# Mixed values of a 16-head attention: 32x32 matmuls of one sequence and two heads, in place of matmuls against a block-diagonal buffer of shares

### What is the reference?

```python
x = x + depool_block(layernorm(x), ctx)
a = layernorm(x)
xn = rmsnorm(a) * norm_w
q, k, v = (heads(xn @ W.T + b) for W, b in ((Wq, bq), (Wk, bk), (Wv, bv)))   # (64, 16, 32, 16)
scores = einsum('bhqd,bhkd->bhqk', q, k) * 16 ** -0.5      # causal, within a sequence of 32
out = einsum('bhqk,bhkd->bhqd', softmax(scores), v)        # the mixed values
x = x + xn + (out @ Wo.T + bo)
x = experts(layernorm(x))                                  # 8 experts, 256 tokens each
```

### What was edited?

- The shares are no longer copied to a block-diagonal buffer, nor the values to a padded one. TensorE takes the transposed shares `ST` and the values `VB` as they are: one 32x32 matmul for each sequence and each pair of heads. Each gives both heads' values with both heads' shares, and half of that is not wanted.
- ScalarE copies the result out with a mask by head in four activations (`head_parts`), and GpSimd adds the two parts into `AT`.
- Mixed values take two halves, two sequences each, with the output projection's two chunks of tile n-3 put one ahead of each half, and TensorE waits for the first half's end before it goes on.
- The values go to a ring of four buffers (so the loop has steps of four), the router's columns to a tensor of their own. `XA` gets two buffers. The two memsets on GpSimd go.

```diff
-                step(n, n % 2)
+                step(n, n)
...
+            def values_out(t):
+                pool.wait_ge(parts_ready, t + 1)
+                if later(t, 1):
+                    pool.wait_ge(o_done, t)
+                nc.gpsimd.tensor_tensor(AT[:, :, :].rearrange("p c q -> p (c q)"), head_parts[:, 0, :], head_parts[:, 1, :], ALU.add).then_inc(at_ready, 1)
             def step(n, j):
+                if live(n - 3):
+                    values_out(n - 3)
                 if live(n):
                     spread(n, j)
...
-            def normed(t):
-                if later(t, 1):
-                    act.wait_ge(xat_done, t)
-                    act.wait_ge(xw_step, 2 * t - 1)
+            def normed(t, j):
+                if later(t, 2):
+                    act.wait_ge(xat_done, t - 1)
+                    act.wait_ge(xw_step, 2 * t - 3)
...
-                nc.scalar.activation(V[:, t, :], bank[3][:, 0:D + NX], ACT.Copy).then_inc(v_ready, 1)
-            def padded(t):
...
+                nc.scalar.activation(VB[:, j, :], bank[3][:, 0:D], ACT.Copy)
+                nc.scalar.activation(token_part[:, t, :], bank[3][:, D:D + NX], ACT.Copy).then_inc(v_ready, 1)
...
-            def weights(t):
...
-                for b in range(BT):
-                    own = slice(b * S, (b + 1) * S)
-                    last = nc.scalar.activation(Ebd[own, :, b, :], ST[own, :, :], ACT.Copy)
-                last.then_inc(e_ready, 1)
             def outputs(t):
                 act.wait_ge(pv_done, t + 1)
                 if later(t, 1):
-                    act.wait_ge(o_done, t)
-                nc.scalar.activation(AT[:, :, :], bank[6][:, 0:D].rearrange("p (c q) -> p c q", c=DC), ACT.Copy).then_inc(at_ready, 1)
+                    act.wait_ge(at_ready, t)
+                for k in range(2):
+                    by_head = bank[5 + k][:, 0:2 * D // 2].rearrange("p (c b r q) -> p c b r q", c=DC, b=2, r=2)
+                    for r in range(2):
+                        to = head_parts[:, r, :].rearrange("p (c b k q) -> p c b k q", c=DC, b=2, k=2)[:, :, :, k, :]
+                        last = nc.scalar.activation(to, by_head[:, :, :, r, :], ACT.Copy, scale=f32c("in_half")[:, r:r + 1])
+                last.then_inc(parts_ready, 1)
...
                 if later(t, 1):
-                    dve.wait_ge(e_ready, t)
+                    dve.wait_ge(pv_done, t)
...
-            def mixed(t):
...
-                for c in range(DC):
-                    for r in range(2):
-                        for a in range(BT):
-                            pair = c * BT + a
-                            last = nc.tensor.matmul(bank[6][a * S:(a + 1) * S, c * P:(c + 1) * P], VP[:, pair, r, :, :].rearrange("p a d -> p (a d)"),
-                                                    Ebd[:, 2 * pair + r, :, :].rearrange("p b q -> p (b q)"), start=r == 0, stop=r == 1)
-                last.then_inc(pv_done, 1)
+            def mixed_inputs(t):
+                if later(t, 1):
+                    pe.wait_ge(parts_ready, t)
+                pe.wait_ge(v_ready, t + 1)
+                pe.wait_ge(st_ready, t + 1)
+            def mixed(t, j, half):
+                for c in range(DC):
+                    for a in range(BT):
+                        for k in range(2):
+                            b, pair = 2 * half + k, c * BT + a
+                            own = slice(b * S, (b + 1) * S)
+                            last = nc.tensor.matmul(bank[5 + k][a * S:(a + 1) * S, (c * 2 + half) * 2 * S:(c * 2 + half + 1) * 2 * S],
+                                                    VB[own, j, pair * S:(pair + 1) * S],
+                                                    ST[own, 2 * pair:2 * pair + 2, :].rearrange("p r q -> p (r q)"), start=True, stop=True)
+                last.then_inc(pv_done if half else pv_half, 1)
...
-                if live(n - 3):
-                    output(n - 3)
                 if live(n - 2):
-                    mixed(n - 2)
+                    mixed_inputs(n - 2)
+                for half in range(2):
+                    if half and live(n - 2):
+                        pe.wait_ge(pv_half, n - 1)
+                    if live(n - 3):
+                        output(n - 3, half)
+                    if live(n - 2):
+                        mixed(n - 2, (j + 2) % 4, half)
```

More of the change, by code:

```diff
@@ L62, in constants @@
         ("half", np.where((p[:, None] % S) // HD == np.arange(2)[None, :], SCALE, 0.0)),
+        ("in_half", (p[:, None] % S) // HD == np.arange(2)[None, :]),
         ("digits", np.broadcast_to(digits.reshape(1, -1), (P, digits.size))),
@@ L166, in perceiver @@
         w_o = sb("w_o", [P, DC, D + NE])
-        XA = sb("XA", [P, D])
+        XA = sb("XA", [P, 2, D])
         XW = sb("XW", [P, D])
@@ L170, in perceiver @@
         XTl = sb("XTl", [P, DC, P], F32R)
-        QK, QKT0, KE, VP, SC, ST, QKT1 = (X[:, t:t + n, :].rearrange("p t d -> p (t d)")
-                                          for t, n in ((0, 2), (2, 2), (4, 2), (6, 2), (8, 2), (10, 2), (12, 2)))
+        QK, QKT0, KE, SC, ST, QKT1 = (X[:, t:t + n, :].rearrange("p t d -> p (t d)")
+                                      for t, n in ((0, 2), (2, 2), (4, 2), (8, 2), (10, 2), (12, 2)))
         QKT = [b.rearrange("p (a b s) -> p a b s", a=2, b=NP) for b in (QKT0, QKT1)]
         KE = KE.rearrange("p (n h s) -> p n h s", n=NP, h=2)
-        VP = VP.rearrange("p (n a r d) -> p n a r d", n=NP, a=2, r=2)
         SC = SC.rearrange("p (h s) -> p h s", h=NH)
         ST = ST.rearrange("p (h s) -> p h s", h=NH)
-        V = sb("V", [P, NT, D + NX])
+        V = sb("V", [P, NT, D])
+        VB = sb("VB", [P, 4, D])
+        token_part = sb("token_part", [P, NT, NX])
         V_flat = V[:, :, :].rearrange("p t d -> p (t d)")
@@ L185, in perceiver @@
         ssum = sb("ssum", [P, NH])
-        Ebd = sb("Ebd", [P, NH, BT, S])
+        head_parts = sb("head_parts", [P, 2, D])
         bv_all = sb("bv_all", [P, DC, P])
@@ L288, in perceiver @@
         watt_ready = sem("watt_ready")
-        zeroed = sem("zeroed")
         stat1_ready = sem("stat1_ready")
@@ L304, in perceiver @@
         v_ready = sem("v_ready")
-        vp_ready = sem("vp_ready")
         bv_ready = sem("bv_ready")
@@ L311, in perceiver @@
         st_ready = sem("st_ready")
-        e_ready = sem("e_ready")
+        parts_ready = sem("parts_ready")
         ex_ready = sem("ex_ready")
         share_step = sem("share_step")
+        pv_half = sem("pv_half")
         pv_done = sem("pv_done")
@@ L340, in perceiver @@
         logit_bias = sem("logit_bias")
-        values_used = sem("values_used")
         exp_in = sem("exp_in")
@@ L400, in attention_steps @@
             for n in range(4):
-                step(n, n % 2)
[L402 to L406, removed]
+                step(n, n)
+            with eng.Fori(1, NT // 4 - 1) as i:
+                for j in range(4):
+                    step(4 * i + j, j)
+            for n in range(NT - 4, NT + 4):
+                step(n, n % 4)
         def live(t):
@@ L462, in _ @@
                 sp.dma_start(x2_tiles[:, t, :], RES[:, t, 0:D]).then_inc(s_rows, 16)
-            sp.wait_ge(vp_ready, NT)
-            sp.wait_ge(values_used, 1)
+            sp.wait_ge(wl_ready, DC)
             for j in range(2):
@@ L477, in _ @@
         def _(pool):
-            nc.gpsimd.memset(Ebd[:, :, :, :], 0.0).then_inc(zeroed, 1)
             pool.wait_ge(s_bf16, 16)
@@ L531, in _, with residual @@
             pool.wait_ge(xh_ready, NT)
-            nc.gpsimd.memset(VP[:, :, :, :, :], 0.0).then_inc(zeroed, 1)
             pool.wait_ge(s_late, 16)
-            def residual(t):
+            def residual(t, j):
                 pool.wait_ge(xa_ready, t + 1)
-                nc.gpsimd.tensor_tensor(XW[:, :], XA[:, :], row("norm_w"), ALU.mult).then_inc(xw_step, 1)
+                nc.gpsimd.tensor_tensor(XW[:, :], XA[:, j, :], row("norm_w"), ALU.mult).then_inc(xw_step, 1)
                 pool.wait_ge(xw_step, 2 * t + 1)
@@ L549, in spread @@
                 pool.wait_ge(qkt_ready, t + 1)
-                nc.gpsimd.tensor_tensor(KE[:, :, :, :], QKT[j][:, 1, :, :].unsqueeze(2).broadcast_to([P, NP, 2, S]),
+                nc.gpsimd.tensor_tensor(KE[:, :, :, :], QKT[j % 2][:, 1, :, :].unsqueeze(2).broadcast_to([P, NP, 2, S]),
                                         f32c("half").unsqueeze(1).unsqueeze(3).broadcast_to([P, NP, 2, S]), ALU.mult).then_inc(ke_ready, 1)
             pool.wait_ge(bo_ready, 1)
-            residual(0)
+            residual(0, 0)
+            def values_out(t):
[3 more added lines that the diff above has]
+                nc.gpsimd.tensor_tensor(AT[:, :, :].rearrange("p c q -> p (c q)"), head_parts[:, 0, :], head_parts[:, 1, :], ALU.add).then_inc(at_ready, 1)
             def step(n, j):
+                if live(n - 3):
+                    values_out(n - 3)
                 if live(n):
@@ L559, in step @@
                 if live(n + 1):
```

(110 more changed lines are left out.)

### What did one profiled run look like?

How to read it: one execution, slowest core, us unless ns; L and a number is a source line. 1 busy time by engine, 2 the same in 40 slices (tenths; PEclk the granted TensorE clock), 3 DMA queues, 4 the chain that set the end, 5 groups by cost and what they waited for, 6 DMA issues and landing times.

```text
span 370.4 us, 8928 instructions
## 1 busy us (share of the span) xinstructions
PE 268.8 (73%) x3025; PEld 226.4 (61%) x3041; DVE 257.6 (70%) x688; ACT 189.6 (51%) x395; POOL 217.2 (59%) x199
## 2 busy tenths in 40 slices
PE   0557697657989899898640112599999998999891
PEld 0334465446767677676420000599999897999891
DVE  4997557947889989898748777654757748674530
ACT  0476435116686877867524000346847556584650
POOL 6996349334354554634007950334989898988753
PEclk9988699968999999999955555559999999999996
DMA  8990000630001010110117230104272756726222
GB/s 241 363 385 30 1 1 2 218 124 2 30 30 57 28 57 28 51 36 32 58 57 227 58 113 0 30 28 143 30 257 35 252 108 192 256 40 200 28 30 28
DMA packets 24922, 35.98 MB, mean 97 GB/s; under 512 B 2113, under 2 KB 19521, under 8 KB 24769
## 3 DMA queue, kind: packets, MB, share of 16 engines
q1 hardware_dynamic: 21824, 31.45, 24.9%
q0 software_dynamic: 3072, 4.20, 6.6%
HBM read 29.35 MB, written 6.29 MB: 96 GB/s over the span
## 4 chain that ended last, share of the span: by engine, by line
PE 55%; DVE 21%; issue 12%; POOL 5%; DMA 2%; ACT 1%; DVEq 1%; SPq 0%; ACTq 0%; POOLq 0%
PE bank L1553 10%; PE bank L1393 10%; PE bank L1545 7%; PE bank L1427 5%; PE bank L1404 5%; PE bank L1418 5%; DVE CTX L1141 4%; PE bank L1319 4%; PE bank L1500 3%; DVE CTX L1267 2%; POOL W2l L594 2%; POOL out L624 2%; DMA X<-in_x 2%; PE bank L1327 1%; PE bank L1310 1%
## 5 line engine op out<-in xcount | busy, mean ns | idle before, releaser
L550 POOL TENSOR_TENSOR X<-X,cf 128x512 f32<-128x512 f32 x16 | 16.6, 1039 | 55.9 <-DVE X L1024 45.5
L594 POOL TENSOR_TENSOR W2l<-V,W2h 128x1024 fp32r<-128x1024 f32 x16 | 42.1, 2632 | 1.0 <-ACT W2h L787 1.0
L732 ACT ACTIVATE Ebd<-X 32x512 f32<-32x512 f32 x64 | 40.0, 624 | 3.9 <-DVE X L1049 3.3
L624 POOL DMA_INDIRECT out<-CTX,IDX x16 | 32.8, 2051 | 13.3 <-DVE CTX L1267 11.2
L1545 PE MATMUL bank<-XETf,CTX 128*128 128x256 f32 x128 | 39.9, 394 | 0.0
L1545 PE MATMUL bank<-rounded,W1h 128*128 128x256 f32 x128 | 38.8, 385 | 0.0
L1553 PE MATMUL bank<-W2h,rounded 128*128 128x256 f32 x128 | 37.1, 290 | 1.8 <-POOL W2l L594 1.0
L1553 PE MATMUL bank<-W2l,rounded 128*128 128x256 f32 x128 | 36.0, 282 | 0.0
L1553 PE MATMUL bank<-W2h,HMl 128*128 128x256 f32 x128 | 36.0, 281 | 0.0
L1393 PE MATMUL bank<-rounded,XTh 128*128 128x512 f32 (+1 forms) x128 | 31.0, 366 | 4.4 <-ACT XTh L705 2.8
L1253 DVE TENSOR_TENSOR HMl<-bank,rounded 128x512 fp32r<-128x512 f32 x32 | 22.0, 690 | 17.1 <-ACT rounded L798 16.4
(11 more groups left out here) (209 smaller groups left out, 794.9 us busy)
## 6 DMA issues: line engine op xcount, KB each, us to landing
CTX<-in_w SPq DMA_DIRECT2D x16, 512.0 KB, 6.7
V<-in_w SPq DMA_DIRECT2D x8, 1024.0 KB, 5.6
CTX<-in_ctx SPq DMA_DIRECT2D x4, 1024.0 KB, 12.5
X<-in_x SPq DMA_DIRECT2D x4, 512.0 KB, 7.2
out<-RES SPq DMA_DIRECT2D x16, 128.0 KB, 1.7
x<-RES SPq DMA_DIRECT2D x16, 128.0 KB, 1.8
CTX<-in_b SPq DMA_DIRECT2D x1, 1024.0 KB, 8.8
V<-in_w_qkv SPq DMA_DIRECT2D x1, 768.0 KB, 13.3
```

The costliest lines, as they stand in the source:

```text
L594: nc.gpsimd.tensor_tensor(W2l[:, f, :], W2[:, j, f, :], W2h[:, f, :].bitcast(F32), ALU.subtract).then_inc(w2l_ready, 1)
L624: nc.gpsimd.indirect_dma_start(out[:, :], bass.IndirectOffsetOnAxis(ap=IDX[:, e, h:h + 1], axis=0), Y[:, j, h, :], None, compute_op=ALU.ad ...
L732: last = nc.scalar.activation(Ebd[own, :, b, :], ST[own, :, :], ACT.Copy)
```

### What were the times without the change?

| What | Value |
|---|---|
| Time, median of 3 runs | 372.67 us (372.28 to 375.13) |
| The profiled execution | 372.3 us; its span in the trace 370.4 us |
| Busy over the span | TensorE 73%, VectorE 70%, ScalarE 51%, GpSimd 59% |
| Chain that ended last, by engine | TensorE 55%, VectorE 21%, issue 12%, GpSimd 5% |
| From 133 to 146 us, busy | TensorE 11.71 of 13.00 us, VectorE 11.72, ScalarE 9.74, GpSimd 6.39; granted TensorE clock 1.00 |
| From 182 to 190 us, busy | TensorE 5.22 of 8.00 us, ScalarE 3.67; granted TensorE clock 0.59 |

### What was predicted before the run?

The prediction took two about equally long loops, TensorE's and the softmax's, to bound the 6.48 us attention step. 372.7 us plus 1.5 in steady steps minus 2.5 at the attention's end gave 371.7 us, range 367.5 to 381.

### Faster or slower?

New time over old: 1.0062, so slower.

| | Before | Changed |
|---|---|---|
| Time, median (20 runs each) | 372.04 us (370.55 to 375.13) | 374.16 us (373.12 to 376.71) |
| Ratio to the kernel before | | 1.0062, 95% interval 1.0040 to 1.0084 |
| The profiled execution | 372.3 us, span 370.4 us | 373.73 us, span 371.9 us |
| Busy: TensorE, VectorE, ScalarE, GpSimd | 268.8, 257.6, 189.6, 217.2 us | 272.2, 258.4, 157.4, 229.7 us |

A forecast was written before the change was run, and what follows sets the result against it.

The forecast's parts named there:

- within 1%: Whole kernel: time stays within 1% of the kernel before; chance 0.52, against 0.22 for faster and 0.26 for slower.
- the sum: Whole kernel: 372.7 us, plus 1.5 for the steady steps, minus 2.5 at the attention's end, gives 371.7 us.
- The end of the attention gives 2 to 3 us back: Last tile, nothing overlapping: about 3.5 us of copies go, 1.3 us of longer copies, add and halves come.
- The steady steps don't gain from the copies that go: Steady steps: removing 3.1 us of ScalarE copies a step buys nothing; the softmax loop, left unchanged, is as long.
- TensorE adds 0 to 0.2 us a step, 1.5 us in all: Steady steps: 2.7 us between scores and next tile, against the other loop's 2.6; about +1.5 us over 14 steps.
- The mixed values take 1.1 us on TensorE, as the scores: TensorE, each step: as many instructions of the same shape as the scores, so about 1.1 us, as before.
- the way to 387 us: Strongest opposing case, mixed values: two tiles run at a time, 2.2 us, steps 1.2 us longer; no chance of its own.
- Two more changes between large and small tiles, 0.15 to 0.2 us each: TensorE, each step: two added switches of tile size, estimated at 0.15 to 0.2 us each, beside a new wait.

### Why was the prediction wrong, point by point?

The forecast was 371.7 us, 1 us under the 372.67 us then known, in a range of 367.5 to 381. The kernel took 374.16 us, inside the range but on the other side of the 372.04 us of the kernel before: ratio 1.0062 (1.0040 to 1.0084). That it stayed within 1%, as was held likeliest, is in part luck. By the traces the end of the attention came out 4.7 us worse than the 2.5 us of gain in the sum, while the steady steps cost 0.9 us less than the 1.5 us in it, and 1.2 us fell away in stretches that the sum had no term for.

**The main cause.** After the last tile's queries, keys and values nothing hides a wait any more. That stretch, the drain, runs from the last XTh to the last residual add: 25.14 us in the changed kernel, 22.96 us before. The removal of the block-diagonal copies does help this stretch (below), but the change also put TensorE's wait for tile n-2's shares ahead of the output projection of tile n-3. So an operation whose input is ready waits for one that isn't, and VectorE, which works in order, holds the next softmax back behind the residual add. With the projection put first in the last steps only, the stretch took 22.09 us and the kernel 371.95 us (ratio 0.9981). With that wait alone added to the kernel before, its stretch went from 22.96 to 25.88 us and its time to 375.91 us (ratio 1.0089, against 372.55 us beside it).

**The second cause, of two thirds of its size.** Four masked copies and an add on GpSimd stand between mixed values and projection, where one copy stood: 2.10 us against 0.49 us for the last tile. With one plain copy in their place for the last three tiles (mask, second bank and add left out) the stretch took 23.14 us. With both causes away it took 19.02 us and the kernel 368.15 us (ratio 0.9881). That is 3.94 us less than the stretch before the change: so much is gained where the block-diagonal copies go, and the two causes together take 6.12 us. The two runs with one plain copy leave out work that the result needs, so they show the size of the costs and are no kernels to use.

The steps of the prediction:

- *The end of the attention gives 2 to 3 us back* (3.5 us of copies go, 1.3 us come; that leaves 2.2 us, and the sum took 2.5). This is the step that failed: the end cost 2.2 us. The copies did go, worth some 3.9 us, but the order of the projection, 3.05 us, was no term of the sum at all, and masked copies, add and halves together were sized at 1.3 us, where copies and add alone measured 1.6 us on the last tile, and another 0.45 us by slowing VectorE's multiplication for tile 14. The diff shows the new order plainly, but the prediction priced halves and waits in the steady steps, where the shares are long there, and not at the end.
- *The steady steps don't gain from the copies that go, since the loop over scores, maximum, subtraction, exponential and XTh is as long as TensorE's.* Held: ScalarE lost 32 us of work in all and waits 2.7 us a step for VectorE instead, and the step went from 6.466 to 6.513 us.
- *TensorE adds 0 to 0.2 us a step, 1.5 us in all.* The steps cost 0.56 us over 12, and not on TensorE, which had up to 0.46 us to spare in each. VectorE's residual add waited 0.2 to 0.5 us for the projection's second chunk, moved behind the first half; since VectorE had stood idle 0.36 us behind that add before, only 0.05 us of it lengthened the step. With both chunks ahead of the halves the step was 6.451 us.
- *The mixed values take 1.1 us on TensorE, as the scores.* Near: 0.45 us for each half, 0.9 us in all, and the way to 387 us, in which tiles of two groups of rows run two at a time, didn't come.
- *Two more changes between large and small tiles, 0.15 to 0.2 us each.* Too small by half, without harm, as TensorE had time to spare: in the trace the weight loads stand idle 0.34 us before each half. The Trainium skill, TensorEngine Tiling (Array Packing), Key Properties, says that a change of tiling mode drains TensorE. The trace agrees for the change to the small tiles, with those 0.34 us, and 0.67 to 0.68 us when the clock is at its lower level; for the change back, from the scores to the projection, it shows 0.09 us between the weight loads (152.94 to 153.03 us).

What stays open: how much of the drain's loss is the clock, as no run held the clock apart from the order. The traces bound it. The early fall goes with the order: TensorE went to its lower level (1.2 GHz) at some 178.2 us in the changed kernel, while it stood idle for 2.60 us, and at some 178.4 us with short copies in the same order, but only at some 181.5 to 182.8 us in the three runs with the projection first in the last steps, and at 183.4 us before the change. At the lower level a projection chunk of two instructions takes 1.22 us instead of 0.71, and from the first chunk to VectorE's add it is 3.23 us (178.99 to 182.22), where a steady step has 1.99 us (153.04 to 155.03). So some 1.2 us of the wait for that add are the clock's, an estimate from these rows. Of the 3.05 us that the order costs, 1.25 us lie ahead of the last shares, where this wait stands; the other 1.80 us lie behind them, where TensorE is at its lower level in both kernels.

### What carries over to other kernels?

In a software pipeline, check each new order twice: in the steady steps, where every wait is hidden, and in the last steps, where a wait placed ahead of an operation that doesn't need it is no longer hidden; put what is ready ahead of what has to wait. Work taken off an engine that waits each step for another buys only what the drain shows of it. And the longer way out of PSUM (more copies, another engine) is to be priced in the drain, not by the busy time of an engine with slack.

### What did the runs show of the hardware that was not expected?

- VectorE's multiplication and GpSimd's add, which both read two inputs from SBUF, slow each other. VectorE's multiplication of the shares takes 0.69 us; started 0.12 us after GpSimd's add of the parts it took 1.14 us (at 176.81), and 1.25 us where it started 0.03 us after it (at 170.08). Where GpSimd started second, as at 150.77 in the changed kernel, VectorE kept its 0.69 us and the add took 1.08 us instead of 0.72. The Trainium skill, SBUF — State Buffer, SBUF: two separate sides, says that a VectorE instruction with two SBUF inputs and a GpSimd instruction that reads SBUF contend for a shared pair of ports, which the one that starts first has for its whole instruction while the other is blocked. The trace agrees in that it is the second that is longer in each of these rows. By a full block, as an estimate from the rows, the multiplication would have taken 1.29 and 1.39 us; it took 1.14 and 1.25, some 0.15 us less.
- In the rows from 152.01 to 155.37 us of the changed kernel, 32x32 matmuls that use two of the four groups of rows with all four groups of columns, each result of a group of rows in its own bank, were no slower than the scores, which use four tiles on the diagonal: 32 instructions in 0.45 us (14 ns each) against 64 in 1.10 us (17 ns each).
